# Attention start: keys of the first chunk in four quads, first row maxima placed before later loads

## The edit

The load of the first chunk's keys, which put all 16 heads in three DMAs, is cut into four loads (one per quad of heads) of three DMAs each, with a semaphore per quad; the first unit of each of the blocks 0 to 3 waits for its own quad. The issue order of SyncE is changed: quad 0's keys come where the whole chunk's keys were, quad 1's after the queries of block 1, and the placing of block 0's maxima (which waits for GpSimd's last part) now stands ahead of the queries of blocks 2 and 3, of their keys, and of the keys of chunk 1. The other chunks' keys are loaded as before. TensorE's and VectorE's orders are the same.

```diff
-            k_loaded = [sem1(f"k_loaded{c}") for c in range(NCH)]
+            k_loaded = {c: sem1(f"k_loaded{c}") for c in range(1, NCH)}
+            first_keys = [sem1(f"first_keys{q}") for q in range(QUADS)]
...
+                    def load_first_keys(quad):
+                        sp.wait_ge(parts_stored[1], 16)
+                        heads = slice(QUAD * quad, QUAD * (quad + 1))
+                        for b in range(PARTS):
+                            sp.dma_start(k_rows[b * PARTS * DK:(b + 1) * PARTS * DK, 0, heads, :],
+                                         k_parts[0, heads, :, :, :].rearrange("h d a t -> (d a) h t")
+                                         ).then_inc(first_keys[quad], 16)
...
                     store_queries(0)
                     store_keys(0)
                     load_queries(0)
-                    load_keys(0)
+                    load_first_keys(0)
                     store_queries(1)
                     store_keys(1)
                     load_queries(1)
+                    load_first_keys(1)
                     store_queries(2)
                     store_keys(2)
-                    load_queries(2)
-                    load_queries(3)
                     store_queries(3)
                     store_keys(3)
+                    place_max(0)
+                    load_queries(2)
+                    load_first_keys(2)
+                    load_queries(3)
+                    load_first_keys(3)
                     load_keys(1)
-                    place_max(0)
                     place_max(1)
                     load_keys(2)
                     load_keys(3)
...
+                        if u == 0 and c == 0:
+                            pe.wait_ge(first_keys[b], 16 * PARTS)
-                        if b % QUADS == 0 and kc == c:
+                        if b % QUADS == 0 and kc == c and c >= 1:
                             pe.wait_ge(k_loaded[c], 16 * PARTS)
```

## What the kernel has to compute

```python
T, N_EMBD, N_HEAD, DK = 2048, 128, 16, 8
x1 = layernorm(x)
q, k, v = split(einsum('btc,oc->bto', x1, w_attn), 3)      # each to (b, head, t, DK)
attn = einsum('bhqd,bhkd->bhqk', q, k) * DK ** -0.5
attn = where(triu(ones((T, T)), k=1), -inf, attn)
out = einsum('bhqk,bhkd->bhqd', softmax(attn), v)
x = x + layernorm(einsum('btc,oc->bto', out, w_proj))
# then six layers of local attention (window 32) and feed-forward on x
```

## Where the time went without the edit

| what | value |
|---|---|
| median of 3 runs | 2352.11 us (2350.71 to 2353.52) |
| profiled execution | 2354.17 us, its span 2350.0 us |
| busy, whole span | PE 92%, DVE 85%, ACT 74%, POOL 48% |
| 30 to 40 us: PE busy, granted clock, DMA share | 5.44 us, 0.71, 0.92 |
| 40 to 50 us | 6.73 us, 0.50, 0.82 |
| 50 to 60 us | 4.13 us, 0.50, 0.18 |
| 60 to 70 us | 9.67 us, 0.75, 0.00 |
| 160 to 200 us (40 us) | 39.09 us, 1.00, 0.06 |

### Profiler output for the unedited kernel

How to read it: one execution, slowest core, us unless ns; L and a number is a source line. 1 busy time by engine, 2 the same in 40 slices (tenths; PEclk the granted TensorE clock), 3 DMA queues, 4 the chain that set the end, 5 groups by cost and what they waited for, 6 DMA issues and landing times. The chain is left out here.

```text
span 2350.0 us, 54287 instructions
## 1 busy us (share of the span) xinstructions
PE 2163.6 (92%) x21396; PEld 1330.1 (57%) x21396; DVE 2005.9 (85%) x2768; ACT 1742.3 (74%) x2070; POOL 1135.5 (48%) x507
## 2 busy tenths in 40 slices
PE   5899999995699999999999999999999999999994
PEld 2333332323366666666666666666666666666662
DVE  6579899704799999999999999999999999999984
ACT  2345565693588888888888888888888888888872
POOL 1000000002666666666666666666656666666640
PEclk7789999997899999999999999999999999999998
DMA  5200000002011111101111111111111101111000
GB/s 140 57 12 13 11 12 6 1 1 88 19 38 37 28 46 54 39 28 36 57 37 41 34 46 46 37 38 33 51 46 37 38 28 54 48 35 41 28 29 27
DMA packets 54852, 87.97 MB, mean 37 GB/s; under 512 B 16265, under 2 KB 37575, under 8 KB 54599
## 3 DMA queue, kind: packets, MB, share of 16 engines
q1 hardware_dynamic: 54599, 84.46, 12.9%
HBM read 29.51 MB, written 4.19 MB: 14 GB/s over the span
## 5 line engine op out<-in xcount | busy, mean ns | idle before, releaser
L968 POOL TENSOR_TENSOR prod_s<-qk_n,tab 128x1024 f32<-128x1024 f32 x192 | 456.1, 2376 | 538.8 <-DVE qk_n L1103 538.8
L1363 PE MATMUL pj<-wqkv_sb,xs 128*128 128x512 f32 x1152 | 562.3, 611 | 14.0 <-ACT xs L1230 7.2
L1052 POOL TENSOR_TENSOR rnorm<-ssum,minus_half 128x32 f32<-128x32 f32 x96 | 521.9, 5436 | 32.8 <-DVE ssum L1097 29.2
L524 ACT ACTIVATE probs<-st 128x1024 f32<-128x1024 f32 (+3 forms) x320 | 272.6, 894 | 207.3 <-PE st L612 104.7
L453 DVE TENSOR_REDUCE mpart<-sc 128x1 f32<-128x512 f32 (+3 forms) x640 | 347.5, 602 | 80.2 <-PE sc L589 51.8
L1363 PEld LDWEIGHTS pj<-wqkv_sb,xs 128*128 128x128 f32 x1152 | 197.5, 191 | 167.0 <-issue 149.9
L1091 DVE TENSOR_REDUCE ssum<-squares 128x16 f32<-128x1024 f32 x192 | 228.5, 1210 | 36.2 <-ACT squares L1241 34.6
L1117 DVE TENSOR_TENSOR prod_c<-prod_c,prod_s 128x1024 f32<-128x1024 f32 x192 | 234.6, 1222 | 3.3
L1110 DVE TENSOR_TENSOR prod_c<-qk_n,tab 128x1024 f32<-128x1024 f32 x192 | 233.1, 1214 | 0.1
L1255 ACT ACTIVATE qbd<-tb 64x1024 f32<-64x1024 f32 x192 | 195.2, 1017 | 50.5 <-PE tb L1372 49.4
L1391 PEld LDWEIGHTS sb<-kt,qbd 128*64 128x64 f32 x6144 | 205.1, 145 | 46.6 <-issue 46.6
(11 more groups left out here) (133 smaller groups left out, 3832.7 us busy)
## 6 DMA issues: line engine op xcount, KB each, us to landing
v_odd<-v_even SPq DMA_DIRECT2D x96, 384.0 KB, 3.5
v_odd<-v_even SPq DMA_DIRECT2D x96, 128.0 KB, 3.4
wqkv_sb<-in_L_ffn_Wqkv_dram SPq DMA_DIRECT2D x18, 512.0 KB, 3.7
q_rows<-q_parts SPq DMA_DIRECT2D x48, 96.0 KB
k_rows<-k_parts SPq DMA_DIRECT2D x12, 384.0 KB
wo_sb<-in_L_ffn_Wo_dram SPq DMA_DIRECT2D x6, 512.0 KB, 4.1
rot<-const_rot_dram SPq DMA_DIRECT2D x1, 2048.0 KB, 9.1
w_sb<-in_L_ffn_W_dram SPq DMA_DIRECT2D x6, 341.0 KB
```

The lines of the kernel that those rows point to most:

```text
L524: a.activation(probs[n % 2][:, 2 * r:2 * r + 2, off:BANK], st_bank[r][:, :, off:BANK], ACT.Exp, scale=float(DK) ** -0.5).then_inc(exp_done ...
L968: eng.tensor_tensor(dst[:, :, ::-1, :], src, table.broadcast_to([P, HEADS, 2, DIM_HEAD // 2]), ALU.mult).then_inc(sin_done[p], 1)
L1052: g.tensor_tensor(rnorm[:].rearrange("p k h -> p (k h)"), ssum[:].rearrange("p k h -> p (k h)"), minus_half[:, 0:2 * HEADS], ALU.pow).then ...
L1363: last = pe.matmul(pj[:, r * BANK:(r + 1) * BANK], xs[s][:], wqkv_sb[:, cols], start=True, stop=True)
```

## Forecast, written ahead of the run

At the start of attention it saw TensorE bound by two waits for DMA data, not arithmetic. Gains of 4.1 and 5.5 us less 1.0 made 8.6 us off 2352.1: 2343.5 us, range 2339.5 to 2349.

## On the chip

About level: a run takes 0.3% less time than it did.

The changed kernel takes 2344.98 us (median of 12 runs, 2338.48 to 2354.51) where the kernel before takes 2352.64 us (12 runs, 2349.74 to 2356.65). The ratio is 0.997, with a 95% interval of 0.9958 to 0.9982: about 7 us faster, between 4 and 10. The profiled execution took 2346.7 us, its span is 2342.5 us (before: 2354.17 and 2350.0).

What follows compares the result with a forecast made beforehand.

Steps and rivals of the forecast that it cites:

- First term: Start of attention: a quarter of the first keys' bytes lands by 30.8 us instead of 34.94, gaining 4.1 us.
- Second term: Wait before block 0's second pass: with the queue drained, maxima take 3.5 us from issue to use, not 9.0, gaining 5.5.
- I charge 1 us: Second pass: block 2's queries and keys, issued after block 0's maxima, land around 51 us, about when needed; 1 us lost.
- only move earlier: The rest, TensorE-bound with a granted clock of 1.00 from 160 us, should shift earlier without further change.
- The strongest way to slower: Attention: repeated waits for held-back loads and block 1's maxima, over 10 us, low clock prolonged; about 2358 us; slower: 0.05.

## Afterwards

### Why the prediction was right, and where its terms were off

The prediction was 2343.5 us, in a range of 2339.5 to 2349, and the kernel took 2344.98 us. The direction, the size and the mechanism of the gain were right. That the sum came so close is in part luck: the gain until the second pass (the pass over scores that needs block 0's row maxima) was put at 9.6 us and was 12.0, the loss behind it was put at 1.0 us and was 4.3, and the two errors offset each other.

**The main cause.** The time went down because block 0's maxima, three DMAs of 4 KB each, no longer stand on SyncE's queue behind the keys of chunk 1. In the kernel before, they were issued at 46.71 us and TensorE could use them at 55.70 us; in the changed one they are issued at 40.59 us and usable at 43.74 us. With this reordering alone, and the keys loaded whole, the kernel took 2349.3 us against 2352.78 us before, and its second pass started at 49.49 us instead of 55.70. With the quads alone it took 2357.4 us, slower than before, and its second pass still started at 55.73 us after a wait of 14.3 us. The quads pay only together with the reordering: near the end of attention, at the copy of block 14's values out of the accumulator, the reordering alone is 4.6 us ahead of the kernel before, and both together 7.65 us.

**First term: the first keys, 4.1 us.** The prediction said that a quarter of the bytes would land before TensorE had finished the values' projections. They did: the wait of 4.19 us went, and the first score came 4.7 us earlier (30.23 for 34.94 us). About 0.3 us of that is probably not the quads': the first stores were issued 0.35 us earlier in this execution (16.78 for 17.13 us).

**A gain that the prediction left out.** From the first score to the issue of the maxima it assumed the same time as before. It was 10.36 us (30.23 to 40.59) instead of 11.77 us (34.94 to 46.71), 1.4 us less. TensorE came from its projections without a break and kept full speed until about 37 us: a mask matmul of 128 columns took 0.22 us until then and 0.31 us from 37.5 us on, where in the kernel before it took 0.31 us from the first, after the wait of 4.19 us. The granted clock from 30 to 40 us was 0.85 and not 0.71. The Trainium skill, page "TensorE: Matmul & The Clock Gate", section "Part 1: The HAM clock gate", says that idleness puts the array at half its clock and activity releases it again. The kernel before agrees; in the changed kernel the clock fell at 37 us although none of the waits listed since 30.23 us was longer than 0.26 us.

**Second term: the placing, 5.5 us.** The prediction allowed 3.5 us from the issue of the maxima to their use, 1.8 for issuing and 1.7 for landing, and 3.15 us were measured (40.59 to 43.74), 1.84 of them issuing, against 8.99 before: 5.8 us gained. Together the second pass started 12.0 us earlier, where 9.6 had been forecast.

**The term that failed: "I charge 1 us" for the loads held back.** The prediction looked for the loss at block 2's queries and keys, which are now issued after the maxima. TensorE had no wait for data there. The loss was 4.3 us (11.96 us of lead at the second pass, 7.65 at the copy of block 14), and it came at block 4's queries and just behind, a place that the forecast had "only move earlier". These queries stand on the queue behind the keys of chunks 2 and 3, 2.3 MB, and those behind block 1's maxima. In two profiles of the changed kernel TensorE waited 6.73 and 4.38 us for them, and in both they were usable at 80.8 to 80.9 us: 10.0 us before the 90.91 us of the kernel before. So 2.0 us of the lead were gone by there. At block 1's second pass TensorE itself still led by 11.95 us (62.48 and 74.43 us), but the keys ahead of block 4's queries were issued only 10.4 us earlier (61.30 and 71.66 us): block 1's maxima were issued 11.1 us earlier (58.75 and 69.84 us), and their three issues took 2.50 us instead of 1.77.

The other 2.3 us went behind that wait. From block 4's first score to the copy of block 1 TensorE was busy without a break, with 39 matmuls in both kernels, and needed 7.35 us in the changed one, 1.1 us more than the 6.21 us before. Mean clock and busy times of these two stretches, the changed kernel first (the columns are the stretch, its length, the busy time and instructions of PE, PEld, DVE, ACT and POOL, then the granted clock, DMA share and GB/s):

```profile
80.92:88.27 7.35, 7.35 (x39) 2.89 (x40) 3.46 (x5) 2.71 (x5) 0.00 (x0) 0.50 0.14 42
```

```profile
90.91:97.12 6.21, 6.21 (x39) 2.47 (x40) 3.36 (x5) 2.71 (x4) 0.00 (x0) 0.61 0.17 51
```

The clock is 0.50 there, and 0.61 in the kernel before, which had waited only 3.40 us. The same stretch took 7.29 us in the second profile of the changed kernel (after 4.38 us of waiting), 7.34 with the reordering alone (after 5.05 us) and 7.34 with the quads alone (after 10.00 us). So in these profiles the longer wait was paid for a second time, behind it. To the next copy TensorE needed 19.03 us instead of 18.07, at about the same clock (0.68 and 0.69); 0.7 us of that is a longer wait for block 3's maxima (2.96 and 2.29 us).

**What removing that wait showed.** A prediction that had named the wait would still have overrated its removal. With block 4's queries issued ahead of those keys the wait disappeared, TensorE waited 4.3 us for block 2's maxima behind the same 2.3 MB, and the kernel took 2346.36 us, no less than the changed kernel. With the keys of chunks 2 and 3 issued 40 us and 60 us later it took 2342.78 us, 2.2 us less, with intervals that overlap (0.9936 to 0.9964 and 0.9958 to 0.9982 of the kernel before). The same delay in the order of the kernel before gave 2350.6 us, so the change is worth 7.8 us there and 7.7 us without the delay. In two profiles of the changed kernel with that delay, from two chips, block 14's copy came at 498.26 and at 490.55 us.

**The strongest way to slower** had the held-back transfers make TensorE wait again and again, over 10 us in all. The kind was right and the size was not: the two waits that count, 2.5 us for block 0's maxima and 6.7 us for block 4's queries, are less than the 4.2, 8.3 and 3.4 us that they replace. The kernel with the quads alone came to such a time (2357.4 us, with waits of 14.3 and 10.0 us), but by another way: there the maxima stayed behind the keys of chunk 1.

### What to carry to other kernels

On a single DMA queue that is served in the order of issue, ask of every small transfer that an engine will wait for what bulk stands ahead of it, and put it ahead of all that is needed later; here, making an earlier step faster cost time until that was done. Then follow the lead event by event: the next small transfer behind bulk is an appointment, and time gained ahead of it becomes waiting there, and here the longer wait was followed by a stretch at a lower clock. Cutting a transfer so that its first consumer can start on a part pays where the consumer of that consumer is free to move as well.

### What the runs showed of the hardware

The granted clock of TensorE moves blocks by microseconds, as the waits do, and does so unevenly. From 76 to 140 us it changes between 0.50 and 1.00, the two levels of 1.2 and 2.4 GHz, within each block. From one copy to the next, block 1 took 14.0 us at a mean clock of 0.86 (the changed kernel with the keys of chunks 2 and 3 issued later, second profile, 65.53 to 79.57 us) and 17.0 us at 0.70 in that kernel's first profile (70.41 to 87.38). That is 2.9 of the 7.7 us between the two profiles; 3.2 us were there before, at the start of block 1's second pass (62.90 and 66.12 us), with a wait of 2.07 and of 4.29 us. The Trainium skill says in the section "Part 1: The HAM clock gate" of "TensorE: Matmul & The Clock Gate" that the same kernel shows different numbers of slow matmuls from run to run; these two profiles of one kernel agree, though they are also from two chips.

In the 12 timed runs of the changed kernel the mean granted clock of the run goes with its time, from 0.958 at 2338.48 us to 0.952 at 2354.51 us. Where that spread of 16 us arises stays open, as none of the slower runs was profiled. In eight of the nine profiles, of six kernels, the span behind block 14's copy was 1842.7 to 1843.1 us, while the copy itself came at 490.55 to 511.59 us. The ninth is the kernel before with those keys issued later: block 14's copy at 499.82 us and a span of 2346.4 us, 3.7 us more behind the copy. Part of the reason is the clock, which was 0.76 in the 100 us behind that copy and 0.82 in the same 100 us of the kernel before.

The order of arrival on the queue held closely. Block 4's queries, with the keys of two chunks ahead of them, were usable 14.3 us after the start of their issue in one profile of the changed kernel and 14.7 us in the other (66.65 to 80.92 us and 66.14 to 80.79 us). The Trainium skill, page "DMA: Bandwidth & Descriptors", section "Queues, rings and completion order", says that each DMA engine takes the descriptors of a queue's ring in their order; the trace agrees, since three transfers of 4 KB issued from 46.71 us behind 1.15 MB took until 55.70 us, and three from 40.59 us with the queue empty until 43.74 us.
